# Scores of all four tiles by row groups, the gate in fp32 by strips: a gated cross-attention and mixture kernel

### Which function is being tuned?

```python
x = x + tanh(g_xattn) * xattn(layernorm(x), ctx)          # 16 heads of 16, 64 keys, fp32
    # q = x @ Wq.T + bq ; k, v from ctx (16, 64, 256)
    # probs = softmax(q k / 4 + mask) ; out = probs v
x = x + tanh(g_ffn) * ffn(layernorm(x))
    # logits = x @ gate_W.T + gate_b            (8 experts)
    # top1 = argmax(logits)
    # base = x @ wi_W.T + wi_b                  (F = 1024)
    # for expert i: inter = relu(base + (x @ lora_A[i].T) @ lora_B[i].T)
    #               out += (top1 == i) * (inter @ wo_W.T + wo_b)
```

### Which lines change?

All four tiles now take their scores by row groups, from the split queries and keys where they lie; the stacked operands, their copies by DMA, and the copies of the maxima into them are gone. Tiles 2 and 3 use the banks fb2, fb3, sc0 and sc1 for the scores, so all four are bound at once. The gate takes its queries in fp32 (a new copy `x1f` by ScalarE) against the raw fp32 weights, 40 columns wide, by four strips of 32 queries each, and the addition of a second half on VectorE is gone. VectorE's split of x1 waits for that copy. The hidden layer takes both terms of the high part before the first wait for the low part. The orders of TensorE, ScalarE, VectorE and GpSimd change from tile 1 and 2 on: `queries(2)` ahead of the first gate, `turn_x1(1)` behind the last hidden bank, the gates one or two quarters of an output later, parts of the last hidden layer ahead of `turn_lowrank(3)`.

```diff
+        x1f = sb("x1f", [P, KT, T])
...
-        qs = sb("qs", [P, NP, T], F32R)
-        nmT = qs[MROW:STK, :, :]
-        mr = sb("mr", [P, PARTS, T], F32R)
-
-
-        nm = sb("nm", [P, U - PARTS, NT, H])
-        nmr = sb("nmr", [P, PARTS, NT, PT, PR])
+        mr = sb("mr", [P, 2, T], F32R)
+
+
+        nm = sb("nm", [P, 2, NT, PT, PR])
...
-        gate_ps = my[:, 0:NT * 2 * GW].rearrange("p (t a g) -> p t a g", t=NT, a=2)
-        lg = gate_ps[:, :, 0, :]
-        eqt = my[:, NT * 2 * GW:NT * (2 * GW + E)].rearrange("p (t e) -> p t e", t=NT)
+        gate_ps = my[:, 0:NT * GW].rearrange("p (t g) -> p t g", t=NT)
+        lg = my[:, NT * GW:2 * NT * GW].rearrange("p (t g) -> p t g", t=NT)
+        eqt = my[:, 2 * NT * GW:NT * (2 * GW + E)].rearrange("p (t e) -> p t e", t=NT)
...
+        def scores_ps(a, r):
+            return fb[r] if a < PARTS else (fb[2], fb[3], sc[0], sc[1])[r]
...
-            def stack_keys(*terms):
-                for s in terms:
-                    if s == 0:
-                        sp.wait_ge(km_done, KT * NB)
-                    if s == 2:
-                        sp.wait_ge(kml_done, KT * NB)
-                    for j in range(PT):
-                        src = (kml if s == 2 else km)[j * PR:(j + 1) * PR, NB - 1, :, 2 * j:2 * j + 2, :]
-                        copy(kbd[s * PR:(s + 1) * PR, j:NP:PT, :, :], src).then_inc(kbd_in, DMA)
-
-            def stack_queries(u):
-                for s in (0, 2, 1):
-                    (ql_done if s == 1 else qh_done).wait(sp, u)
-                    if s == 0 and u > PARTS:
-                        sT_full.wait(sp, u - 1)
-                    for j in range(PT):
-                        copy(qs[s * PR:(s + 1) * PR, j:NP:PT, :], (ql if s == 1 else qh)[j * PR:(j + 1) * PR, :, :]
-                             ).then_inc(qs_in.sem, DMA)
...
             place_mask()
-            stack_keys(0, 1)
             place_queries(2)
-            stack_keys(2)
-            stack_queries(2)
             store(0, 0)
             place_queries(3)
-            stack_queries(3)
             store(0, 1)
...
@@ -416,13 +384,13 @@
             wi_low(0)
             rstd_x(2)
             wi_low(1)
-            gate_weight_low()
             rstd_x1(0)
             keys_high(1)
             lowrank_low()
             keys_low(1)
-            wo_low(0, 2, 4, 6)
+            wo_low(0, 2)
             rstd_x1(1)
+            wo_low(4, 6)
...
-            def gate_weight_high():
+            def gate_bias():
                 act.wait_ge(k_in, DMA)
-                act.activation(gA[:, :, 0, :], g_raw, ACT.Copy).then_inc(gA_hi, 1)
                 act.wait_ge(clear_done, 1)
                 act.activation(gb_b[:, 0:E], gb_c, ACT.Copy).then_inc(gb_done, 1)
...
+            def rows_of_maxima(a):
                 mT_full.wait(act, a)
-                act.activation(mr[:, a, :], nmT_ps[a], ACT.Copy).then_inc(mT_done.sem, NQ)
-
-            def maxima_rows(a):
-                mT_full.wait(act, a)
-                if a > PARTS:
-                    sT_full.wait(act, a - 1)
-                for i in range(NQ):
-                    act.activation(nmT[:, 2 * i:2 * i + 2, :], nmT_ps[a].unsqueeze(1).to_broadcast([H, 2, T]), ACT.Copy
-                                   ).then_inc(mT_done.sem, 1)
+                act.activation(mr[:, a % 2, :], nmT_ps[a], ACT.Copy).then_inc(mT_done.sem, 1)
 
             def probabilities(a, *banks):
                 for i in banks:
                     sT_full.wait(act, a, i)
                     if i == 0:
                         pv_full.wait(act, a - 2)
-                    held = slice(i, NP, PT) if a < PARTS else slice(2 * i, 2 * i + 2)
-                    act.activation(pT[:, a % 2, held, :], pairs_of(fb[i] if a < PARTS else sc[i % 2]), ACT.Exp,
+                    act.activation(pT[:, a % 2, i:NP:PT, :], pairs_of(scores_ps(a, i)), ACT.Exp,
                                    scale=SCALE).then_inc(pT_done.sem, 1)
 
             def split_x1(a):
                 x1T_full.wait(act, a)
                 act.activation(x1h[:, a % 2, :, :], pairs_of(my), ACT.Copy).then_inc(x1h_done.sem, 1)
+                gate_full.wait(act, a - 1)
+                act.activation(x1f[:, :, :], pairs_of(my), ACT.Copy).then_inc(x1f_done.sem, 1)
...
             normalize_x1(0)
-            first_rows(1)
+            rows_of_maxima(1)
             split_x1(0)
             probabilities(1, 0, 1, 2, 3)
+            split_queries(2)
+            mask_one_hot()
+            lowrank_rows(0)
             wo_high(0)
-            split_queries(2)
-            lowrank_rows(0)
-            mask_one_hot()
             wo_high(1)
-            stacked_heads()
             hiddens(0, 0)
             hiddens(0, 1)
+            hiddens(0, 2)
             normalize_x1(1)
-            hiddens(0, 2)
+            hiddens(0, 3)
             split_x1(1)
-            hiddens(0, 3)
-            maxima_rows(2)
+            rows_of_maxima(2)
             normalize_x(3)
             probabilities(2, 0, 1)
             lowrank_rows(1)
...
-            def first_bias(u, *banks):
-                for i in banks:
-                    if u == 0 and i == 1:
+            def bias(a, *banks):
+                for r in banks:
+                    if a == 0 and r == 1:
                         ql_done.wait(pe, 0)
-                    if u > 0 or i >= KT:
-                        smax_done.wait(pe, u, i)
-                    add_bias(fb[i], u)
-
-            def first_scores(u, *groups):
+                    if a == 1 or a == 0 and r >= KT:
+                        smax_done.wait(pe, a, r)
+                    elif a >= PARTS and r < KT:
+                        hl_done.wait(pe, a - PARTS, 2 + r)
+                    elif a >= PARTS:
+                        smax_done.wait(pe, a, r)
+                    if a == PARTS:
+                        pe.wait_ge(bT_done, 2)
+                    add_bias(scores_ps(a, r), a)
+
+            def scores(a, *groups):
                 for g in groups:
-                    ql_done.wait(pe, u, g)
-                    if u == 0:
-                        pe.wait_ge(kml_done, g + 1)
+                    ql_done.wait(pe, a, g)
+                    if a % PARTS == 0:
+                        pe.wait_ge(kml_done, by_batch(a) * KT + g + 1)
                     for keys, rows in ((km, qh), (km, ql), (kml, qh)):
                         for r in range(PT):
                             part = slice(r * PR, (r + 1) * PR)
-                            pe.matmul(fb[r][:, g * T:(g + 1) * T], keys[part, 0, g, 2 * r:2 * r + 2, :].rearrange("p h k -> p (h k)"),
+                            pe.matmul(scores_ps(a, r)[:, g * T:(g + 1) * T],
+                                      keys[part, by_batch(a), g, 2 * r:2 * r + 2, :].rearrange("p h k -> p (h k)"),
                                       rows[part, g, :], start=False, stop=False)
 
-            def first_maxima(u):
-                mT_done.wait(pe, u)
+            def subtract_maxima(a):
+                mT_done.wait(pe, a)
                 pe.wait_ge(one_hot, 1)
                 for g in range(KT):
                     for r in range(PT):
                         part = slice(r * PR, (r + 1) * PR)
-                        last = pe.matmul(fb[r][:, g * T:(g + 1) * T], hot[part, g, :, :].rearrange("p h k -> p (h k)"), mr[part, u, :],
-                                         start=False, stop=g == KT - 1)
+                        last = pe.matmul(scores_ps(a, r)[:, g * T:(g + 1) * T], hot[part, g, :, :].rearrange("p h k -> p (h k)"),
+                                         mr[part, a % 2, :], start=False, stop=g == KT - 1)
                         if g == KT - 1:
                             last.then_inc(sT_full.sem, 1)
-
-            def scores(a, *banks):
-                for i in banks:
-                    if i == 0:
-                        qs_in.wait(pe, a)
-                        if a == PARTS:
-                            pe.wait_ge(kbd_in, TERMS * PT * DMA)
-                            pe.wait_ge(one_hot, 2)
-                            pe.wait_ge(bT_done, 2)
-                    if i < 2:
-                        smax_done.wait(pe, a, 2 + i)
-                    else:
-                        pT_done.wait(pe, a, i - 2)
-                    out = sc[i % 2]
-                    add_bias(out, a)
-                    mT_done.wait(pe, a, i)
-                    for j in (2 * i, 2 * i + 1):
-                        last = pe.matmul(out[:, j % 2 * T:(j % 2 + 1) * T], kbd[0:STK, j, :, :].rearrange("p h k -> p (h k)"),
-                                         qs[0:STK, j, :], start=False, stop=j % 2 == 1)
-                    last.then_inc(sT_full.sem, 1)
...
-            def first_values(a, *banks):
+            def values(a, *banks):
                 for i in banks:
                     if i == 0:
                         if a == 0:
                             pe.wait_ge(vone_done, 2)
```

(179 more changed lines are left out.)

15 lines of the change are left out of this document (2 added, 13 removed).

### What did one profiled run look like?

One profiled execution on the slowest core, in us unless ns is written; L12 is line 12 of the kernel. 1 busy time (PEld: TensorE's weight loads), 2 busy tenths in 40 slices (PEclk: granted clock), 3 DMA queues, 4 the chain that ended last, 5 costly groups with the idle time before them and its releaser, 6 DMA issues.

```text
span 109.2 us, 2986 instructions; the slowest of 8 cores (107.4 to 109.2 us)
## 1 busy us (share of the span) xinstructions
PE 100.0 (92%) x1217; PEld 88.9 (81%) x1217; DVE 65.9 (60%) x189; ACT 50.9 (47%) x95; POOL 37.5 (34%) x71
## 2 busy tenths in 40 slices
PE   4999989849989899897999999999999999999990
PEld 3768647747769788696999999799999989899990
DVE  5667999069647979795523288847127816525211
ACT  4328075980877784728653323385522460142100
POOL 6127398476996747606200004500000450000000
PEclk9999999975999999999999999999999999999999
DMA  2999999303412042343100053441010001100011
GB/s 44 260 260 380 246 213 346 54 3 84 114 36 55 16 107 65 81 112 76 48 6 0 0 123 80 112 126 52 16 41 0 0 0 51 48 3 0 0 48 48
DMA packets 6799, 9.15 MB, mean 84 GB/s; under 512 B 1055, under 2 KB 5024, under 8 KB 6658
## 3 DMA queue, kind: packets, MB, share of 16 engines
q1 hardware_dynamic: 6786, 8.97, 31.2%
HBM read 4.91 MB, written 1.05 MB: 55 GB/s over the span
## 4 chain that ended last, share of the span: by engine, by line
PE 68%; SPq 11%; DVE 10%; issue 4%; ACT 3%; DMA 2%; ACTq 0%
SPq L256 11%; PE fb L852 6%; PE fb L853 6%; PE fb L854 5%; PE fb L879 5%; PE fb L619 5%; PE fb L881 5%; PE fb L880 5%; PE sc L778 4%; PE fb L861 3%; DVE nmr L1067 2%; PE sc L722 2%; DMA qs<-ql 2%; PE fb L691 2%; PE my L814 2%
## 5 line engine op out<-in xcount | busy, mean ns | idle before, releaser
L852 PE MATMUL fb<-x1h,wi 128*128 128x256 f32 x64 | 18.6, 291 | 0.0
L879 PE MATMUL fb<-wo,hh 128*128 128x256 f32 x64 | 18.6, 290 | 0.0
L1147 DVE SCALAR_TENSOR_TENSOR hl<-fb,hh 128x512 fp32r<-128x512 f32 x16 | 10.9, 684 | 12.4 <-ACT hh L557 12.4
L880 PE MATMUL fb<-wo,hh 128*128 128x256 f32 x64 | 17.9, 279 | 0.0
L881 PE MATMUL fb<-wo,hl 128*128 128x256 f32 x64 | 17.9, 279 | 0.0
L853 PE MATMUL fb<-x1l,wi 128*128 128x256 f32 x64 | 17.8, 278 | 0.0
L854 PE MATMUL fb<-x1h,wi 128*128 128x256 f32 x64 | 17.8, 278 | 0.0
L557 ACT ACTIVATE hh<-fb 128x512 fp32r<-128x512 f32 x16 | 9.6, 597 | 17.5 <-PE fb L861 17.5
L852 PEld LDWEIGHTS fb<-x1h,wi 128*128 128x128 f32 x64 | 12.1, 189 | 0.2
L853 PEld LDWEIGHTS fb<-x1l,wi 128*128 128x128 f32 x64 | 12.1, 189 | 0.0
L879 PEld LDWEIGHTS fb<-wo,hh 128*128 128x128 f32 x64 | 12.0, 188 | 0.0
(11 more groups left out here) (160 smaller groups left out, 237.2 us busy)
## 6 DMA issues: line engine op xcount, KB each, us to landing
xt<-x SPq DMA_DIRECT2D x4, 256.0 KB, 7.7
wi_raw<-wiT SPq DMA_DIRECT2D x2, 512.0 KB, 7.5
wo_raw<-woT SPq DMA_DIRECT2D x1, 1024.0 KB, 12.7
qs<-qh SPq DMA_DIRECT2D x16, 64.0 KB, 2.0
y<-x SPq DMA_DIRECT2D x8, 128.0 KB, 1.7
qm<-bT SPq DMA_DIRECT2D x4, 128.0 KB, 2.6
qm<-qh SPq DMA_DIRECT2D x4, 128.0 KB, 3.0
qs<-ql SPq DMA_DIRECT2D x8, 64.0 KB, 2.0
```

What stands on the lines that cost most here:

```text
L852: pe.matmul(out, wi[:, 0, k, c], x1h[:, f % 2, k, :], start=k == 0, stop=False)
L879: pe.matmul(o, hh[:, i, c], wo[:, i, 0, :], start=i == 0, stop=False)
L880: pe.matmul(o, hh[:, i, c], wo[:, i, 1, :], start=False, stop=False)
L1147: dve.scalar_tensor_tensor(hl[:, 2 * i:2 * i + 2, :], pairs_of(fb[i]), 0.0, hh[:, 2 * i:2 * i + 2, :].bitcast(F32), ALU.max, ALU.subtract) ...
```

### How fast was the old version?

| what | value |
| --- | --- |
| time, median of 3 runs | 110.66 us (109.83 to 110.87) |
| time of the profiled execution | 111.17 us |
| its span, slowest core (core 5) | 109.2 us |
| spans of the 8 cores | 107.4 to 109.2 us |
| TensorE matmul (PE) busy | 100.0 us, 92% |
| VectorE / ScalarE / GpSimd busy | 65.9 / 50.9 / 37.5 us |
| chain that ended last | PE 68%, SyncE's queue 11%, VectorE 10%, issue 4%, ScalarE 3%, DMA 2% |

### What was expected?

TensorE, busy 92% of the span, was taken to bound the kernel. The terms -1.6 + 0.6 - 2.2 + 0.7 summed to -2.5 us, or 108.1 us, range 106.7 to 110.0.

### Faster or slower?

Faster: a run takes 3.5% less time than it did.

The changed kernel takes 106.62 us (106.13 to 106.93) against 110.77 us for the kernel before in the same comparison: ratio 0.965, 95% interval 0.957 to 0.973, so about 3.9 us less (0.035 x 110.8). On another chip the ratio was 0.963 (0.959 to 0.966).

What follows compares the result with a forecast made beforehand.

Steps and rivals of the forecast that it cites:

- The gate's term, -1.6 us: Gate matmuls on TensorE: fp32 strips save about 0.4 us a tile against 0.89 us, 1.6 us in four tiles.
- The scores' term, +0.6 us: Scores of tiles 2 and 3: row groups 0.3 us dearer a tile, 0.6 us in two; the bias stays.
- The waits that go, -2.2 us: TensorE waits gone or filled: stacked queries 0.8, routed rows about 0.5, normalised x1 0.5, low part before first gate 0.4.
- The new waits, +0.7 us: Low part later by about 0.6 us every tile; four banks held, Exps and low-rank rows late in tile 3: 0.7 us.
- The removal of the copies gives no more than their wait.: SyncE copies, 11% of the chain, nearly all beside a busy TensorE: removing them gives only their wait.

### Why was the prediction right on the direction and 1.4 us short of the gain?

**The main cause.** The change gains because three parts only pay together. With the row groups alone (and the orders of tiles 2 and 3 that came with them) the kernel took 1.001 of the time before. Row groups and the new order of tile 1 took 0.977, row groups and the fp32 gate 0.987, all three 0.965 (0.963 on another chip). So with the row groups in, the order is worth 2.4% (1.001 to 0.977) and the gate 1.4% (1.001 to 0.987). Without them the same order is worth 0.3% (0.997), and the gate costs 2.1% (1.021). In the medians of the stretches behind the first turn of x1, which leave a start of uneven length out, the order takes 2.7 to 3.0 us with the row groups and 1.4 without, and the gate takes 1.0 to 1.3 us with them and adds 3.4 us without, all of it in the stretch with the copies of tile 2 (23.5 to 26.9 us).

What stood in the way were the stacked queries: SyncE issued 18 copies in a row, most of them 0.63 us apart, and they landed when TensorE needed them. With the order alone TensorE came 1.8 us earlier and the copies 1.5 us, and the wait was 0.5 to 1.6 us on all eight cores. With the gate alone the wait was 1.9 to 3.4 us on seven cores; only 0.4 us of it is TensorE's coming earlier, and most of the rest is that the copies took longer, for a reason that stays open. Behind it TensorE ran at a granted clock of 0.50 on five cores, for some 3 us (the lower of its two levels, 1.2 GHz; steps of 0.21 us where 0.12 had been). So it is shown that the gate alone meets the copies and loses; that it loses as much as 2.1% isn't explained in full. The row groups weren't tried without the later orders of tiles 2 and 3, so which of the two lets the gate pay in those tiles isn't told apart.

The row groups alone gained nothing, since a wait of 0.44 to 0.47 us for VectorE's row maxima took the place of the one for the copies, and the scores cost 0.55 us more; the new order of tile 1 removed that wait too.

The Trainium skill, in the page TensorE: Matmul & The Clock Gate, section HAM oscillation, describes this pattern, a wait for a DMA and then matmuls at half the clock; the traces of the kernel with the gate alone agree with the pattern, behind waits of 1.9 to 3.4 us.

**The gate's term, -1.6 us.** Right as a block: the gate's records took 3.48 us before and 1.72 us after, -1.76 us. But 0.6 us of it was given back elsewhere, as told in the last point, and with the old gate put back alone the stretches behind the first turn of x1 took 1.2 us more. It was also right only together with the new orders, in which the gates stand later: in the old ones the copy of 0.6 us ahead of the low part brought waits of up to 0.9 us a tile, and 0.8 us less gate in tiles 2 and 3 gave no time there (some 0.2 us of that is the longer step of the last point).

**The scores' term, +0.6 us.** Right in the sum, by two misses that cancel. Products and maxima of tiles 2 and 3 took 1.91 us stacked and 2.28 us by row groups, +0.37 us where 0.6 were forecast. The bias matmuls, which were to stay as they were, took 0.18 us more: +0.55 us together.

**The waits that go, -2.2 us.** This step was sized too small for tile 1 and a little too large for the copies. From the first turn of x1 to the first output the kernel lost 2.58 us, of which the gate is 0.46, so the order brought 2.1 us, where the prediction had 1.4 us for the waits there (0.5 for the routed rows, 0.5 for the normalised x1, 0.4 for the low part). The idle column was read as the whole price of a wait. It counts from a record's modelled end, and a full matmul's record lasts 0.28 us while the next could start 0.12 us after it. The wait for the normalised x1 in the kernel before, core 5:

```profile
43.91 0.50 PE L680 MATMUL sc<-km,qm 128*128 128x256 f32 x2
44.92 0.84 PE L814 MATMUL my<-ident,x1n 128*128 128x128 f32 x4 [0.51 <-ACT x1n L501]
```

The idle column says 0.51 us. From the first record of the upper row to the turn of x1 passed 1.01 us, and two such matmuls take 0.24 us where nothing waits, so that the wait cost 0.77 us. For the copies the prediction took the 0.8 us of the slowest core; the median of the eight was 0.5 by the idle column and 0.7 from start to start.

**The new waits, +0.7 us.** The step that failed most. It was argued that four banks at once, four Exps and the low-rank rows behind them would hold TensorE up in tile 3, and that the later low part would do so in each tile. In the trace after TensorE waits for none of these, on no core. The later low part is a real cost, and the orders filled it: with the old order of tile 1 and everything else of the change TensorE waited 0.85 us for it ahead of the first gate, and with the new one not at all. The stretch with the scores of tile 3 is 0.3 us longer although its gate is 0.4 us shorter; scores and bias are 0.3 us of that and the longer step below about 0.2, and the rest isn't told apart.

**The sum.** From the first turn of x1 on the kernel is 3.6 us shorter. Gate (-1.8), scores (+0.55), the waits of tile 1 (-2.1), the wait for the copies (-0.7) and the longer step (+0.6) make -3.4 us of it. The 106.6 us measured lie at the lower end of the range that was given, 106.7 us.

**"The removal of the copies gives no more than their wait."** Right as a sum, and the row groups alone show it (1.001). Wrong as a reading of the kernel: a chain that ends together with the busiest engine is a second limit, and with the copies left in, the order gave 0.3% and the gate a loss.

**Not foreseen: the first 29 us.** There TensorE's work is unchanged, and that part is 0.9 us shorter, nearly all in one stall inside the first values, where the views of the profile name nothing that TensorE waits for. Its median over the cores was 1.6 us before and 0.6, 1.1 and 0.8 us in the three profiles with all three parts, and 1.4 to 2.1 us in the six other profiles of this study. The traces fit a stall that waits for a block of code, as told in the last section. Why the block comes earlier with all three parts stays open: no single part brings it, and holding back the 1 MB load of wo left the stall at 1.8 us. The kernel was 3.9 us faster by its time where 2.5 were predicted; the stall is up to 0.9 of that.

**Given back: the places of tiles.** In the changed kernel and in both kernels with the fp32 gate and only part of the rest, the output matmuls behind 60 us came every 119.3 ns, in every one without that gate every 117.7 ns. With the same instructions and the tiles allocated where they lay before, 117.7 ns came back, and 0.6 us over the stretches behind the first turn of x1; the ratio, 0.962 (0.957 to 0.967), can't tell that from 0.963. Which tile's place matters wasn't tried.

### What carries over to other kernels?

Before summing what a change takes off the busiest engine, look for a chain on another queue that ends just as that engine needs it: its small wait says nothing of how soon it becomes the limit, and its removal, worth nothing alone, can be what lets everything else through. Read the price of a wait from start to start, against the same records where nothing waits, and not from the idle column. A delay of 0.6 us cost nothing where the order had work to put in front of it, and 0.4 to 0.6 us where it had none, so a new data flow and a new order have to be costed together.

### What did the runs show of the hardware?

- **A stall of 0 to 3.2 us at one fixed point of TensorE's program.** Wherever it shows in the ten profiles, it comes behind the same 109 records of the first values. In the kernel before, core 5:

```profile
PE sc L778 <- issue: 1.9, 1, 1.9
```

  The traces fit a stall that waits for a packet of the queue that the page of the profile lists as one for instructions; in the kernel before:

```profile
q8 instruction: 9, 0.15, 0.6%
```

  By the start times of these packets (16 KB each) in the traces, TensorE goes on 2.1 to 2.6 us after the start of the one near 21 us, on all 75 cores that have a stall, of 80 in the ten profiles; on the five without one it had started 2.2 to 2.9 us before TensorE got there. On core 5 of the kernel before the packet starts at 20.82 us and TensorE stands from 21.10 to 23.20 us. The packet starts at 19.8 to 20.0 us in the median in the three profiles with all parts of the change, and at 20.8 to 21.6 us in the seven others; what sets that isn't shown. The Trainium skill, page Runtime: NRT & Kernel Launch, section Instruction fetch mechanics, says that an engine's sequencer fetches its code in blocks by a DMA queue of its own, and that the cost of crossing is mostly hidden. The traces agree with the blocks, and at this border 1.4 to 2.1 us, the medians of seven profiles, were not hidden. Behind it the clock fell on 14 cores of seven profiles, all with a stall of 1.8 us or more; it didn't fall on others with up to 2.7 us. In the three profiles with all parts of the change it fell on none.
- **The issue of a copy by SyncE takes 0.6 us, and 0.9 to 2.8 us while a packet of instructions is under way**: all 105 long issues in four profiles, most of them ending 0.4 us behind the packet. That the one holds up the other is inferred from this.
- **The step of full matmuls depends on where tiles lie in SBUF**: 117.7 or 119.3 ns for 128x256 matmuls with the same instructions, on all cores of ten profiles, 1.4%.
- **Sixteen fp32 matmuls of 32 columns of weights by 40 columns, in four strips side by side, take 0.44 us**, 14 ns a record, where eight full ones of 80 columns took 0.81 to 0.92 us: these came every 0.10 to 0.11 us, hardly faster than full ones of 256 columns at 0.12.
